# Router scores in one stacked product per tile, and the head variances from (kv^T Wq G) times the map

**Profiler page.** How to read it: one execution, slowest core, us unless ns; L and a number is a source line. 1 busy time by engine, 2 the same in 40 slices (tenths; PEclk the granted TensorE clock), 3 DMA queues, 4 the chain that set the end, 5 groups by cost and what they waited for, 6 DMA issues and landing times.

```text
span 66.5 us, 1154 instructions; the slowest of 8 cores (65.5 to 66.5 us)
## 1 busy us (share of the span) xinstructions
PE 61.7 (93%) x377; PEld 51.2 (77%) x377; DVE 51.0 (77%) x153; ACT 37.9 (57%) x69; POOL 26.6 (40%) x33
## 2 busy tenths in 40 slices
PE   2999898899999999999999999999999999999920
PEld 1333496889889884489889788799989999999910
DVE  3537398899999976992775999598997899397850
ACT  0440359998947799697896098899439044102000
POOL 3104747750000009607087029739949820040300
PEclk9999999999999999999999999999999999999999
DMA  0898199988993000000000000000000005400224
GB/s 0 133 285 224 46 268 352 259 272 216 331 313 119 3 10 0 0 0 0 0 5 0 0 0 0 0 10 0 0 0 0 0 0 168 149 9 0 84 91 145
DMA packets 3030, 5.80 MB, mean 87 GB/s; under 512 B 448, under 2 KB 2496, under 8 KB 2896
## 3 DMA queue, kind: packets, MB, share of 16 engines
q1 hardware_dynamic: 2416, 5.13, 26.8%
q10 hardware_dynamic: 576, 0.52, 2.5%
q0 software_dynamic: 32, 0.07, 0.4%
HBM read 4.68 MB, written 1.05 MB: 86 GB/s over the span
## 4 chain that ended last, share of the span: by engine, by line
PE 75%; DVE 8%; DMA 5%; POOL 4%; ACT 1%; issue 1%; DVEq 1%; POOLq 0%; ACTq 0%
PE ps_bank L976 25%; PE ps_bank L1059 13%; DMA x_sb<-x 5%; PE ps_bank L1151 5%; PE ps_bank L1040 4%; PE ps_bank L1020 4%; PE ps_bank L1046 4%; PE ps_bank L1043 4%; POOL x_rstd L293 3%; PE ps_bank L990 3%; PE ps_bank L1073 2%; DVE x_stats L590 2%; PE ps_bank L1008 2%; PE ps_bank L1167 1%; PE ps_bank L1162 1%
## 5 line engine op out<-in xcount | busy, mean ns | idle before, releaser
L315 POOL TENSOR_TENSOR hm_lo<-hm,hm_hi 128x512 fp32r<-128x512 f32 (+1 forms) x10 | 13.2, 1337 | 9.5 <-ACT hm_hi L428 9.4
L976 PE MATMUL ps_bank<-w_hi,hm_hi 128*128 128x256 f32 x40 | 11.5, 291 | 0.0
L1059 PE MATMUL ps_bank<-xm,w_sb 128*128 128x256 f32 x40 | 9.7, 383 | 0.0
L976 PE MATMUL ps_bank<-w_lo,hm_hi 128*128 128x256 f32 x32 | 9.0, 280 | 0.0
L976 PE MATMUL ps_bank<-w_hi,hm_lo 128*128 128x256 f32 x32 | 9.0, 280 | 0.0
L1059 PEld LDWEIGHTS ps_bank<-xm,w_sb 128*128 128x128 f32 x40 | 7.1, 190 | 1.0 <-DVE xm L618 0.2
L680 DVE SCALAR_TENSOR_TENSOR hm<-chosen,late_sb,ps_bank 128x512 f32<-128x512 bf16 (+1 forms) x10 | 7.0, 739 | 1.1 <-ACT chosen L396 1.0
L976 PEld LDWEIGHTS ps_bank<-w_hi,hm_hi 128*128 128x128 f32 x40 | 7.5, 188 | 0.4 <-POOL hm_lo L315 0.3
L1220 PE MATMUL ps_bank<-warm 128*128 128x512 bf16 x16 | 6.1, 564 | 1.2 <-DVE warm L864 1.2
L320 POOL TENSOR_TENSOR w_lo<-w_sb,w_hi 128x256 fp32r<-128x256 f32 x4 | 2.8, 727 | 10.6 <-ACT w_last L416 10.6
L330 POOL TENSOR_TENSOR z_rstd<-z_var,minus_half 128x2 f32<-128x2 f32 x4 | 2.8, 690 | 9.4 <-DVE z_var L827 6.6
(11 more groups left out here) (139 smaller groups left out, 141.5 us busy)
## 6 DMA issues: line engine op xcount, KB each, us to landing
w_sb<-w SPq DMA_DIRECT2D x2, 640.0 KB, 8.5
attn_w_sb<-attn_w SPq DMA_DIRECT2D x1, 1280.0 KB, 9.2
late_sb<-late SPq DMA_DIRECT2D x1, 896.0 KB, 11.6
x_sb<-x ACTq DMA_DIRECT2D x4, 128.0 KB, 4.9
x_sb<-x SPq DMA_DIRECT2D x4, 128.0 KB, 4.7
out<-x_sb SPq DMA_DIRECT2D x2, 256.0 KB, 3.1
out<-x_sb SPq DMA_DIRECT2D x4, 128.0 KB, 1.8
early_sb<-early POOLq DMA_DIRECT2D x1, 73.0 KB, 4.4
```

Source lines behind the costliest of these rows:

```text
L315: nc.gpsimd.tensor_tensor(hm_lo[g][0:r, j, :], hm[0:r, j, :], hm_hi[g][0:r, j, :].bitcast(F32), ALU.subtract).then_inc(hm_lo_ready, 1)
L976: return mm(ps, lhs, rhs, start=False, stop=False, skip_group_check=True)
L1059: last = mm(ps_h[n][:, toks], w1_sb[:, c, chunk(j)], xm[:, c, GT * g + PT * first:GT * g + PT * (first + pairs)], start=(c == 0), stop=(c ...
```

**Timings so far.**

- runs: 68.61, 68.86 and 77.05 us, median 68.86
- the profiled execution's own time: 68.27 us
- its span, slowest core (all cores): 66.5 us (65.5 to 66.5)
- granted TensorE clock, all cores: 0.999 to 1.000
- TensorE matmul / weight load busy: 61.7 us (93%) / 51.2 us (77%)
- VectorE busy: 51.0 us (77%)
- ScalarE busy: 37.9 us (57%)
- GpSimd busy: 26.6 us (40%)
- waits of TensorE for another engine, whole span: 1.2, 0.5 and 0.3 us, all in the warm-up and the first token tiles

**Task.**

```python
def attention(xn):                      # linear attention, no softmax, 32 heads of 8
    q, k, v = split(xn @ Wqkv_w.T + Wqkv_b)
    a = einsum('bthd,bshd->bhts', q, k)
    ctx = einsum('bhts,bshd->bthd', a, v)
    g = ctx.transpose(0, 2, 3, 1)       # group norm of each head, over its 8 features and all tokens
    mean = g.mean(axis=(2, 3)); var = ((g - mean) ** 2).mean(axis=(2, 3))
    gh = (g - mean) * rsqrt(var + 1e-5) * gn_w + gn_b
    return gh @ out_w.T + out_b
def ffn(xn):                            # 9 paths of 64 features, one chosen for each token
    xm = taps of xn over tokens t-1, t, t+1
    h = einsum('bsd,pdm->bspm', xm, W1) + b1
    paths = einsum('bspm,pmd->bspd', h, W2) + b2
    scores = tanh(xm @ Wo1 + bo1) @ Wo2 + bo2
    chosen = paths of argmax(scores)
    return layernorm(xn + chosen) * gamma + beta
xn = layernorm(x)
out = x + attention(xn) + ffn(xn)       # x: (8, 1024, 256), D = 256
```

**Change tried.**

- The router's scores become one float32r product per tile. ScalarE takes the tanh twice, once as float32 and once as float32r; VectorE makes the rest and puts it in the 64 free partitions. The weights are stacked in the same way, with two sets of 9 columns.
- (Gram times value weights) and (query weights times Gram) are two products of 256 columns per pass, in place of one over queries and values of 512. Then kv is multiplied with the second and with the query weights (the map), in one place. Head means come from the first column block and from the sum over map times token sums; squares are the elementwise product of both. The products for query times kv, for the means and for the quadratic form go.
- kv, scores and attention row are worked in place in PSUM, with other banks for FFN and attention tiles.
- The attention row is computed right before the output map. One `attention_low` moves behind `mixed_low`, the other to the end of the pair work; `turned_map`, `choices(1)`, `choose(1)` and others change places.
- GpSimd waits for `xnT_lo_ready` before the low parts of W2, for `path_bias_ready` before hidden low part 0, and for `scaled_ready` before low part 5.

```diff
+            pool.wait_ge(xnT_lo_ready, 1)
             w2_low(0)
             w2_low(1)
             w2_low(2)
             w2_low(3)
+            pool.wait_ge(path_bias_ready, 1)
             hidden_low(0)
             hidden_low(1)
             hidden_low(2)
             hidden_low(3)
             hidden_low(4)
             head_pow()
+            pool.wait_ge(scaled_ready, 1)
             hidden_low(5)
...
                 act.wait_ge(h_ready, ROUTER_AT[g] + 1)
                 nc.scalar.activation(router_h[DM:P, g, :], ps_h[ROUTER_AT[g]][DM:P, :], ACT.Tanh,
+                                     bias=bo1_col[DM:P, :])
+                nc.scalar.activation(router_parts[DM:P, g, :], ps_h[ROUTER_AT[g]][DM:P, :], ACT.Tanh,
                                      bias=bo1_col[DM:P, :]).then_inc(router_ready, 1)
...
-                act.wait_ge(x_row_ready, p + 1)
+                act.wait_ge(x_row_ready, PAIRS)
                 if t == 0:
...
             attention_high(0)
             router(0)
+            token_rows()
             mixed_high(0)
-            token_rows()
             mixed_high(1)
...
-            copy_queries_values()
+            copy_values()
+            copy_queries()
             hidden_high(0)
             attention_high(1)
-            query_products()
             bias(4)
             hidden_high(1)
             router(1)
+            turned_map()
             hidden_high(2)
             bias(5)
             bias(6)
-            choices(1)
             hidden_high(3)
             hidden_high(4)
+            choices(1)
             bias(7)
...
-            turned_map()
             hidden_high(9)
+            output_matrix()
             residual_kept(0)
-            output_matrix()
             residual_kept(1)
...
-
             def choose(g):
 
                 dve.wait_ge(scores_done, g + 1)
-                link(nc.vector.tensor_tensor(score[:, :, :], ps_mask[:, 0:GROUP * E].rearrange("p (t e) -> p t e", e=E),
+                parts = ps_mask[:, 0:2 * GROUP * E].rearrange("p (t n e) -> p t n e", n=2, e=E)
+                link(nc.vector.tensor_tensor(score_low[:, :, :], parts[:, :, 1, :],
                                              bo2.rearrange("p (o e) -> p o e", o=1).to_broadcast([P, GROUP, E]),
...
-                link(nc.vector.tensor_tensor(tied[:, :, :], tied[:, :, :],
+                link(nc.vector.tensor_tensor(score, score,
                                              rank.rearrange("p (o e) -> p o e", o=1).to_broadcast([P, GROUP, E]),
                                              ALU.mult))
-                nc.vector.tensor_reduce(choice[:, g, :], tied[:, :, :], AX_X, ALU.max).then_inc(choice_ready, 1)
+                nc.vector.tensor_reduce(choice[:, g, :], score, AX_X, ALU.max).then_inc(choice_ready, 1)
+
+            def router_weights():
+
+                dve.wait_ge(route_in, 16)
+                nc.vector.tensor_copy(wo2_parts[0:DM, 0, :], wo2[DM:P, :])
+                link(nc.vector.tensor_copy(wo2_parts[DM:P, 0, :], wo2[DM:P, :]))
+                nc.vector.tensor_tensor(wo2_parts[DM:P, 1, :], wo2[DM:P, :], wo2_parts[DM:P, 0, :].bitcast(F32),
+                                        ALU.subtract).then_inc(wo2_ready, 1)
+
+            def router_low(g):
+
+                dve.wait_ge(router_ready, g + 1)
+                nc.vector.tensor_tensor(router_parts[0:DM, g, :], router_h[DM:P, g, :],
...
                 for c in range(DC):
-                    last = nc.vector.scalar_tensor_tensor(kv_full[:, c, :], mean_value[:, chunk(c)], key_sum[:, c:c + 1],
-                                                          ps_kv[:, (P + 1) * c:(P + 1) * c + P], ALU.mult, ALU.add)
+                    block = ps_kv[:, (P + 1) * c:(P + 1) * c + P]
+                    after["kv", c] = done(nc.vector.scalar_tensor_tensor(block, mean_value[:, chunk(c)],
+                                                                         key_sum[:, c:c + 1], block, ALU.mult, ALU.add))
+                for c in range(DC):
+                    block = ps_kv[:, (P + 1) * c:(P + 1) * c + P]
+                    dve.wait_ge(dve_done, after["kv", c])
+                    nc.vector.tensor_tensor(kv[:, c, :], block, head_mask, ALU.mult).then_inc(kv_ready, 1)
+
+            def feature_means():
+
+                dve.wait_ge(mapT_ready, 1)
+                for c in range(DC):
+                    last = nc.vector.scalar_tensor_tensor(mean_terms[:, c, :], ps_chain[:, D * c:D * (c + 1)], 1.0 / S,
+                                                          sum_rows[:, :], ALU.mult, ALU.mult,
+                                                          accum_out=mean_part[:, c:c + 1])
                 link(last)
-                nc.vector.tensor_tensor(kv[:, :, :], kv_full[:, :, :],
-                                        head_mask.rearrange("p (o n) -> p o n", o=1).to_broadcast([P, DC, P]),
-                                        ALU.mult).then_inc(kv_ready, 1)
-
-            def query_columns():
-
-                dve.wait_ge(query_ready, 1)
-                nc.vector.tensor_copy(q_cols[:, :, 1], bq_col)
-                nc.vector.scalar_tensor_tensor(q_cols[:, :, 0], query_gram[:, :, P], 1.0 / S, bq_col, ALU.mult,
-                                               ALU.add).then_inc(q_cols_ready, 1)
-
-            def feature_means():
-                dve.wait_ge(means_done, 1)
-                nc.vector.tensor_copy(ctx_cols[:, :, :], ps_small[:, DC:3 * DC].rearrange("p (c n) -> p c n", n=2))\
-                    .then_inc(means_ready, 1)
+                for c in range(DC):
+                    last = nc.vector.tensor_scalar(ctx_mean[:, c:c + 1], ps_square[c][:, D:D + 1],
+                                                   mean_part[:, c:c + 1], None, ALU.add)
+                last.then_inc(means_ready, 1)
+                for c in range(DC):
+                    nc.vector.tensor_copy(ctx_bias[:, c:c + 1], ps_square[c][:, D:D + 1])
 
             def quadratic():
 
-                dve.wait_ge(quad_done, 1)
-                for c in range(DC):
-                    last = nc.vector.scalar_tensor_tensor(quad[:, c, :], ps_quad[:, chunk(c)], 1.0,
-                                                          kv[:, c, :], ALU.mult, ALU.mult,
...
-                dve.wait_ge(dve_done, max(after["dev"], after["quad"]))
-                nc.vector.scalar_tensor_tensor(second[:, :], square_sum[:, :], 1.0 / S, dev[:, :], ALU.mult,
-                                               ALU.add).then_inc(second_ready, 1)
+                dve.wait_ge(dve_done, after["dev"])
+                dve.wait_ge(quad_ready, 1)
...
@@ -798,8 +820,9 @@
 
             def attention_row():
                 dve.wait_ge(row_done, 1)
-                dve.wait_ge(prep_ready, 1)
-                nc.vector.tensor_tensor(attn_row[:, :], ps_row[:, 0:D], row_bias[:, :], ALU.add)\
+                dve.wait_ge(late_in, 16)
+                link(nc.vector.tensor_tensor(ps_row[:, 0:D], ps_row[:, 0:D], beta, ALU.add))
+                nc.vector.tensor_tensor(ps_row[:, 0:D], ps_row[:, 0:D], out_b, ALU.add)\
                     .then_inc(attn_row_ready, 1)
...
                 nc.vector.tensor_tensor(x_sb[:, pair(p), :], x_sb[:, pair(p), :],
-                                        attn_row.rearrange("p (o d) -> p o d", o=1).to_broadcast([P, 2, D]),
+                                        ps_row[:, 0:D].rearrange("p (o d) -> p o d", o=1).to_broadcast([P, 2, D]),
                                         ALU.add).then_inc(x_row_ready, 1)
...
             token_sum()
-            attention_low(0)
             mix_right(2, 1, 2)
+            router_weights()
+            router_low(0)
             centre_gram()
             choose(0)
+            bias_column()
             key_bias()
             mixed_low(0)
             mixed_low(1)
+            attention_low(0)
             mask(0)
             mask(1)
             mask(2)
+            path_rows(0)
             w2_last_low()
             path_biases()
-            path_rows(0)
             value_mean()
             head_blocks()
-            query_columns()
-            row_biases()
+            mask(3)
+            router_low(1)
+            mask(4)
             feature_means()
-            mask(3)
-            mask(4)
+            choose(1)
             quadratic()
-            choose(1)
-            attention_low(1)
+            mask(5)
+            mask(6)
             deviations()
             feature_spread()
-            mask(5)
-            mask(6)
             mask(7)
             head_variance()
             path_rows(1)
@@ -946,11 +973,11 @@
             mask(8)
             mask(9)
             z_statistics(0)
+            z_moments(0)
             attention_row()
             row_added(0)
-            z_moments(0)
+            matrix_low()
             row_added(1)
-            matrix_low()
             z_statistics(1)
             z_moments(1)
             finish(0, 0)
@@ -959,6 +986,7 @@
```

(120 more changed lines are left out.)

72 lines of the change are left out of this document (36 added, 36 removed).

**Forecast.** TensorE was taken to bound the kernel: 1.7 us of work shed, plus 0.2 to 0.4 for fewer precision changes, less a 0.5 us wait ahead of the maps, made about 1.6 us net: 67.2 us, range 66.3 to 68.6.

**Effect.** Run time went down by 0.73%.

The time after is 68.13 us (median of five runs, 67.88 to 68.24); the kernel before took 68.61 us, the median of five (68.41 to 68.86, and one of 77.05). The ratio is 0.9927, with a 95% interval of 0.9898 to 0.9957: about 0.5 us faster, inside the forecast range, but a third of the forecast gain of 1.6 us. The profiled execution took 68.00 us, with a span of 66.2 us (cores 65.4 to 66.2).

What follows compares the result with a forecast made beforehand.

Steps and rivals of the forecast that it cites:

- work out of the order: TensorE's order: query product 0.89, means 0.34, quadratic form 0.44 and scores 0.9 go, 0.86 is added; 1.7 us freed.
- fewer changes between float32 and float32r: At the row beside the map and the scores, fewer precision changes give an estimated 0.2 to 0.4 us more.
- stand ahead of the maps: New wait: one split layer of 1.5 us covers kv's way through VectorE, so TensorE stands still about 0.5 us.
- The Gram products: One Gram product of 3.49 us becomes four units of 0.86, so 3.44: a gain of nothing.
- as long as the other engines keep up: Condition on TensorE's order, from first token tiles to last attention product: what leaves the order leaves the time.
- the attention low part: The moved low parts of the attention end before the products that read them; no loss was counted.
- the other side: Both groups' choices and kv late on VectorE, TensorE waits at four places for 0.6 us each: 69.5 us; no chance given.
- new router work: On VectorE, second part of hidden values, stacked weights and sixth choice operation: some 1.5 us, using most of its idle time.
- GpSimd's waits: They end before the products that read the results; no loss was counted.

**Why the gain was a third of the forecast.**

The kernel got 0.5 us faster (ratio 0.9927, 0.9898 to 0.9957) where 1.6 us had been forecast. The main cause: the change takes about 1.8 us out of TensorE's order, and three waits for operands of other engines take 1.17 us of it back. The largest, 0.61 us, stands ahead of the maps (kv times the query product and times the query weights), because kv comes late from VectorE, which is busy 54.1 us in place of 51.0. With 1.22 us of VectorE's work ahead of kv left out, and TensorE's order as it was, this wait went and the kernel took 67.49 us in place of 68.13; the traces show 0.34 us of that.

Point by point, in us of TensorE. Starts of its products are counted on each core from the token spread, the transposes of the token sums, and are medians over eight cores:

| | forecast | measured |
|---|---|---|
| work out of the order (scores, query product, means, quadratic form, less one product of kv) | 1.7 | 1.77 |
| fewer changes between float32 and float32r | 0.2 to 0.4 | 0 |
| stand ahead of the maps | -0.5 | -0.61 |
| wait for the second choice | 0 | -0.22 |
| wait ahead of the third FFN tile | 0 | -0.34 |
| products behind the map | 0 | -0.20 |
| from the last product to the end | 0 | +0.10 |
| sum | 1.6 | 0.5 |

The 1.77 is worked out: 0.94 us gained by the first FFN product, and the two waits ahead of it, 0.61 and 0.22, added back. The forecast's own terms make 1.4 to 1.6 us; 1.6 takes the upper end. Of the 1.1 us that are missing, 0.56 are the two waits put at nothing, up to 0.4 the changes of precision, 0.20 the products behind the map and 0.11 the stand; 0.07 of work and 0.10 at the end came out better.

- **What TensorE sheds.** The forecast of 1.7 us held. With the scores put back in float32 each set took 0.42 to 0.43 us more, some 0.86 for both, where 0.9 was forecast. The Gram products of 256 columns took as long as those of 512 had (3.51 and 3.49 us).
- **The waits that were not forecast: the step that failed with the most.** The forecast let all work that leaves TensorE's order leave the time "as long as the other engines keep up", and then asked this for one product alone. Two more operands were late. The second choice runs behind the head means on VectorE, and those behind the map: TensorE ends its layer 0.22 us too soon. The tokens of the second pair are written by ScalarE behind five high parts, and the third FFN tile, which now comes 0.9 us sooner, waits 0.34 us for them. With the tokens written ahead of the high parts, and the attention low part left out as well, that wait went (7.44 us from the first FFN product to the end of the map, in place of 7.77). The forecast had named the other side, waits at four places for 0.6 us each on a VectorE without slack, and put 69.5 us on it: there were three, 1.17 us together.
- **The changes of precision: a term that failed outright.** The forecast gave 0.2 to 0.4 us for fewer changes between float32 and float32r, at the row beside the map and at the scores. No run shows such a gain. From the first FFN product to the end of the map it took 7.43 us before. With the row moved back to its old place in the changed kernel it took 7.45 us, and with the row beside the map but the wait for tokens taken away 7.44 us. The row costs 0.67 us between two float32r tiles, and the first float32r product behind it 0.19 us more than usual; beside the map the row costs 0.86, the same sum. At the scores whatever their place saved is in the 0.86 us above, which is no more than the narrower products alone had been forecast to save.
- **The stand ahead of the maps.** Its size was nearly right, 0.61 for 0.5, and so was its kind: kv is late from a VectorE that is busy without a break from the first masks to kv. One split layer between kv's product and the maps is shorter than kv's way through VectorE. But two of its parts were not in the forecast, so that the size came out near is in part luck. The forecast counted 1.5 us of new router work; with the scores as before VectorE only idled in its place, 1.29 us for the slower scores. What came onto kv's way is the attention low part of 1.22 us, which had stood in that idle time before; the forecast asked of it only whether its own readers get it in time. The other part is the low part of the last W2 block, 0.95 us in place of 0.42 beside GpSimd. VectorE has no idle time between that row and kv, so by these rows some 0.5 of the 0.61 us is an estimate of what the overlap costs; no run puts GpSimd's W2 work elsewhere.
- **Waits behind waits.** Taking one away shows the next. With the first attention low part left out the maps began 0.61 us earlier and the second routing product only 0.38; what the choice waited for there was ScalarE's tanh. With the tokens written earlier as well, 0.32 us was won by the end of the map and 0.04 by the last product: the first attention product then waited for the residual, which comes by way of VectorE.
- **GpSimd's waits.** The forecast took them as harmless: they end before the products that read the results. That is so, but their worth is elsewhere: they keep GpSimd's subtractions away from some of VectorE's operations on SBUF. Without the three, cores at a granted clock of 0.999 or 1.000 had spans of up to 71.2 us, in place of 66.5. Without the last alone the kernel took 70.0 to 71.6 us, more than the kernel before (68.89 us in the same session): the scaling of the output weights took 4.1 us on four of eight cores and 0.6 on the others. The whole gain hangs on them. And they do not keep everything apart: some 1.1 of VectorE's 3.1 us more are no work but overlap with GpSimd (0.53 at W2's low part, 0.98 at an operation on 128x2 elements ahead of the residual, which took 0.17 us before and 1.15 after, less 0.37 that such an overlap had cost before at a high part, 0.89 us then and 0.52 after).

The Trainium skill, page "SBUF — State Buffer", section "Who interferes with whom", says that a VectorE `tensor_scalar` in a mode with two ports and a GpSimd instruction exclude each other, and so do a `tensor_tensor` with both inputs in SBUF and a GpSimd instruction that reads SBUF, and that issue order decides who is blocked. The traces agree: the cores on which the scaling started first kept 0.62 us. They differ in one point. By the page the winner holds the ports for its whole instruction; here a VectorE instruction of 0.35 us took 3.86 us, across three of GpSimd's of 1.27 us each.

Open: the 0.20 us by which the products behind the map take longer. They show no wait; the twenty-four matmuls of the first attention tiles took 2.87 us in place of 2.80 and the last eighteen 2.00 in place of 1.95, in every kernel with the new banks and the new order. These make 0.12 of the 0.20. Whether the banks or the order does it wasn't tried.

**What to carry to other kernels.**

- When work is taken from the engine that bounds, list each operand that another engine hands to it behind that point, with its spare time. The gain is the work shed less the excess at each, and they come one behind the other.
- Where GpSimd and VectorE both work on SBUF, look at what each VectorE operation takes with and without GpSimd beside it, and hold the order of their starts by semaphores where it matters. A slip of 0.3 us cost 3.5 us on half of the cores here, and the slowest core counts. An engine's busy time can grow by such overlap with no work added.
- When an operation moves, ask not only whether its own readers get it in time, but what stands behind it at the new place.
- Count milestones from a common event on each core, not from the span's start: before and after the change the cores then agree within 0.1 us, and differences of 0.2 us can be read that runs alone don't show. Look at each core too: in some of the experiments they fell into groups.

**What the runs showed of the hardware.**

- A VectorE `tensor_scalar` of 128x256 float32 on SBUF took 0.35 us alone and 3.86 us when it started after the first of three GpSimd subtractions in a row (3.83 us together); it ended 0.15 us after the last. One of 128x2 took 0.17 us alone and 1.15 us beside such a row of GpSimd's.
- A VectorE `tensor_tensor` of 64x256 on SBUF took 0.42 us alone and 0.95 us beside the last of four GpSimd subtractions in a row.
- VectorE operations with an operand in PSUM did not stretch beside GpSimd: three masks took 2.05 us in the changed kernel and without GpSimd's waits.
- Four float32r matmuls of 18 columns hold TensorE 0.36 us, where eight float32 instructions of 9 columns held it 0.79 us.
